# Attention phase: exponentials over pairs of PSUM banks, one output bank a head, value products eight units at a time

**Profile.** The page is one execution under the profiler, slowest core; times in us unless marked ns, Lnnn a source line. Parts: engine busy times, 40 slices in busy tenths (PEclk is TensorE's granted clock), DMA queues, the critical chain, the costliest instruction groups (busy, mean ns, idle before and its releaser), DMA issues. The chain is left out here.

```text
span 1530.6 us, 26187 instructions
## 1 busy us (share of the span) xinstructions
PE 1292.7 (84%) x7318; PEld 664.3 (43%) x7318; DVE 1010.0 (66%) x2059; ACT 734.7 (48%) x1376; POOL 180.6 (12%) x201
## 2 busy tenths in 40 slices
PE   2695895995885388889999999999999999999953
PEld 1583683783773177752333323333233332333332
DVE  4235335325334555567898878988799897998956
ACT  1331431421421111107777777777677776777710
POOL 0201201211211533320000000000000000000023
PEclk9796895885885688888999999999899999999976
DMA  5400100100100400001111011110011011110100
GB/s 104 57 2 0 49 0 0 49 0 0 49 0 0 48 4 0 0 1 16 18 18 13 6 18 18 17 14 5 18 17 17 8 11 18 17 17 6 13 4 28
DMA packets 74569, 26.12 MB, mean 17 GB/s; under 512 B 62067, under 2 KB 73763, under 8 KB 74454
## 3 DMA queue, kind: packets, MB, share of 16 engines
q1 hardware_dynamic: 74454, 24.75, 11.1%
HBM read 19.92 MB, written 4.81 MB: 16 GB/s over the span
## 5 line engine op out<-in xcount | busy, mean ns | idle before, releaser
L1088 DVE TENSOR_REDUCE mxp<-ps 128x1 f32<-128x512 f32 x1048 | 663.1, 681 | 98.8 <-PE ps L970 94.7
L1071 ACT ACTIVATE prob<-ps 128x512 f32<-128x512 f32 x1024 | 534.4, 602 | 198.9 <-PE ps L980 198.8
L970 PE MATMUL ps<-kb,qb 72*128 72x512 bf16 x1048 | 408.5, 390 | 9.9 <-issue 5.8
L980 PE MATMUL ps<-qb,kb 75*128 75x512 bf16 x1027 | 395.2, 385 | 3.0 <-ACT prob L1071 3.0
L1015 PE MATMUL ps<-prob,vh 128*32 128x512 f32 x2048 | 277.0, 613 | 0.0
L970 PEld LDWEIGHTS ps<-kb,qb 72*128 72x128 bf16 x1048 | 102.4, 98 | 349.2 <-DVE mxp L1088 229.6
L980 PEld LDWEIGHTS ps<-qb,kb 75*128 75x128 bf16 x1027 | 101.3, 99 | 83.1 <-ACT prob L1071 10.4
L695 ACT COPY lv<-ps 128x512 f32<-128x512 f32 x96 | 55.9, 585 | 96.4 <-PE ps L359 96.4
L1015 PEld LDWEIGHTS ps<-prob,vh 128*32 128x32 f32 x2048 | 40.5, 108 | 107.9 <-issue 101.1
L542 DVE TENSOR_TENSOR xs<-ps,xs 128x256 f32<-128x256 f32 x96 | 40.1, 423 | 65.3 <-PE ps L359 65.1
L1172 POOL COPY vh<-v_all 128x128 f32 x16 | 4.7, 293 | 589.8 <-PE ps L1015 574.3
(11 more groups left out here) (270 smaller groups left out, 1265.2 us busy)
## 6 DMA issues: line engine op xcount, KB each, us to landing
qb<-qk_parts SPq DMA_DIRECT2D x162, 32.0 KB
kb<-qk_parts SPq DMA_DIRECT2D x162, 32.0 KB
qk_parts<-qkparts SPq DMA_DIRECT2D x16, 192.0 KB, 2.8
bias<-rel_table SPq DMA_DIRECT2D x16, 120.0 KB
w1e<-in_ffn_w SPq DMA_DIRECT2D x8, 176.0 KB, 2.9
w3e<-in_ffn_w SPq DMA_DIRECT2D x8, 176.0 KB, 3.0
w2e<-in_ffn_w SPq DMA_DIRECT2D x8, 128.0 KB, 2.8
out<-out_res SPq DMA_DIRECT2D x4, 256.0 KB, 2.5
```

The costliest lines, as they stand in the source:

```text
L970: return mm(ps[:, MB + slot % MR, :], qb[buf][0:ROWS, f * P:(f + 1) * P], kb[buf][0:ROWS, blk * 512:(blk + 1) * 512], start=True, stop=True)
L980: return mm(ps[:, EB + (j * NU + u) % ER, :], kb[j][0:KR, kt * P:(kt + 1) * P], qb[j][0:KR, q0:q0 + 512], start=True, stop=True)
L1071: nc.scalar.activation(prob[:, u // QUAD % RING, u % QUAD, :], ps[:, EB + (j * NU + u) % ER, :], ACT.Exp).then_inc(*act_s.ends(f"e{j}.{u}"))
L1088: return v.tensor_reduce(mxp[:, h % 2, f, blk:blk + 1], ps[:, MB + slot % MR, :], AX.X, ALU.max)
```

**Old kernel.**

- median of three runs: 1534.56 us
- the profiled execution's span: 1530.6 us
- TensorE matmuls busy, whole span: 1292.7 us (84%)
- VectorE busy: 1010.0 us (66%)
- ScalarE busy: 734.7 us (48%)
- attention's steady stretch, 1000 to 1200 us: TensorE / VectorE / ScalarE busy: 197.37 / 172.72 / 143.22 us of 200
- granted TensorE clock there: 0.97

**Reference program.**

```python
def _encoder_block(x, Wq, bq, Wk, bk, Wv, bv, Wo, bo, rel_bias, W1, b1, W2, b2):
    d_batch, q_len, d = x.shape
    d_head = d // NB_HEADS
    q = x @ Wq.T + bq
    k = x @ Wk.T + bk
    v = x @ Wv.T + bv
    qm = q.reshape(d_batch * NB_HEADS, q_len, d_head)
    km = k.reshape(d_batch * NB_HEADS, q_len, d_head)
    vm = v.reshape(d_batch * NB_HEADS, q_len, d_head)
    att = jnp.einsum('nqd,nkd->nqk', qm, km)
    att = jax.nn.softmax(att, axis=-1)
    ...
    att_out = jnp.einsum('nqk,nkd->nqd', att + batch_pos, vm)
```

**Patch.** The score banks become two pairs of neighbouring banks; a unit is now two blocks (128 keys x 1024 queries) with one exponential over both. A unit therefore holds two searches, and TensorE's order becomes search, search, scores, scores. The values are multiplied after every eighth search step, for eight blocks in one go, all four query blocks of a key tile in four column groups of one output bank, which holds the whole head. So a head has one copy, one set of transposes, one reciprocal and one scaling, and no adding of halves. The three search banks also serve the transposes of the maxima and of the output. The splitting of the maxima into three bf16 parts moves from VectorE to GpSimd.

```diff
-    NU = NC * QB
-    HT = NC // 2
-    QUAD = 4
-    NV = NU // QUAD
-    ER = 3
-    MR = 3
-    EB, MB, OB = 0, ER, ER + MR
+    NS = NC * QB
+    NU = NS // 2
+    QUAD = QB // 2
+    BATCH = 2
+    NV = NU // (QUAD * BATCH)
+    SLOTS, ER = 3, 2
+    MB, EB, OB = 0, SLOTS, SLOTS + 2 * ER
...
+    def slot_uses(j):
+        uses = []
+        for s in SR:
+            uses.append(f"mx{j}.{s}")
+            uses += [f"nmT{j}"] * (s == TURN) + [f"o{j}"] * (s == TURN_OUT)
+        return uses
...
         def scores(j, u):
...
+            kt, half = divmod(u, QUAD)
+            for i in range(2):
+                q = 2 * half + i
+                ins = mm(ps[:, EB + 2 * (u % ER) + i, :], kb[j][0:KR, kt * P:(kt + 1) * P], qb[j][0:KR, q * 512:(q + 1) * 512],
+                         start=True, stop=True)
+            return ins
...
                 def values(v):
...
-                    for n in range(QUAD):
-                        kt = (QUAD * v + n) % (NU // 2) // 2
-                        ins = mm(ps[32 * n:32 * n + VW, OB + half, :], vh[:, j, kt, :], prob[:, v % RING, n, :],
-                                 start=(v % (NV // 2) == 0), stop=(v % (NV // 2) == NV // 2 - 1))
+                    for kt in range(v * BATCH, (v + 1) * BATCH):
+                        for q in range(QB):
+                            ins = mm(ps[32 * q:32 * q + VW, OB, :], vh[:, j, kt, :], prob[:, kt % RING, q, :],
+                                     start=(kt == 0), stop=(kt == NC - 1))
                     ins.then_inc(*pe_s.ends(f"av{j}.{v}"))
...
+                for s in SR:
+                    h, t = item(j, s)
...
+                    slot_free(f"mx{j}.{s}")
+                    search(h % HPT, t, slot_of(f"mx{j}.{s}")).then_inc(*pe_s.ends(f"mx{j}.{s}"))
+                    if s == TURN:
+                        slot_free(f"nmT{j}")
+                        turn_maxima(slot_of(f"nmT{j}")).then_inc(*pe_s.ends(f"mT{j}"))
+                    if s == TURN_OUT:
+                        slot_free(f"o{j}")
+                        pe.wait_ge(act_s.sem, act_s.now(f"oc{j}", m))
+                        turn_output(slot_of(f"o{j}")).then_inc(*pe_s.ends(f"oT{j}"))
+                    if s % 2:
+                        n = s // 2 + ER
...
+                        hb, ub = unit_before((j + n // NU) % HPT, n % NU)
+                        pe.wait_ge(act_s.sem, act_s.now(f"e{hb}.{ub}", m))
+                        scores((j + n // NU) % HPT, n % NU).then_inc(*pe_s.ends(f"st{j}.{n}"))
+                    if s % 8 == 7:
+                        values(s // 8)
...
-                    nc.scalar.activation(prob[:, u // QUAD % RING, u % QUAD, :], ps[:, EB + (j * NU + u) % ER, :], ACT.Exp).then_inc(*act_s.ends(f"e{j}.{u}"))
+                    nc.scalar.activation(prob[:, quad % RING, 2 * half:2 * half + 2, :], ps[:, EB + 2 * (u % ER):EB + 2 * (u % ER) + 2, :], ACT.Exp).then_inc(*act_s.ends(f"e{j}.{u}"))
...
-        split = [lambda: v.tensor_copy(nms[:, 0, :], nmT[:]),
+        split = [lambda: p_.tensor_copy(nms[:, 0, :], nmT[:]),
...
```

More of the change, by code:

```diff
@@ L830, in attention_phase @@
 def attention_phase(nc, ctx, sb, sem, ps, c, keep):
-    NU = NC * QB
-    HT = NC // 2
-    QUAD = 4
-    NV = NU // QUAD
-    ER = 3
-    MR = 3
-    EB, MB, OB = 0, ER, ER + MR
+    NS = NC * QB
[5 more added lines that the diff above has]
+    MB, EB, OB = 0, SLOTS, SLOTS + 2 * ER
     AHEAD = 24
-    LAST = NU - 1 - AHEAD
-    TURN = LAST + MR + 1
+    LAST = NS - 1 - AHEAD
+    TURN = LAST + 3
     RING = 4
-    FETCH = (NU // 2 + 2, 2)
+    FETCH, TURN_OUT = 1, 5
     NTURN = NT // HPT
     qb, kb, qk_loaded = keep["qb"], keep["kb"], keep["qk_loaded"]
-    prob = sb("prob", [P, RING, QUAD, 512], F32)
+    prob = sb("prob", [P, RING, QB, 512], F32)
     vh = sb("vh", [P, HPT, NC, VW], F32)
@@ L866, in attention_phase @@
     nmr = sb("nmr", [NC, P], F32)
-    rec = sb("rec", [P, 2, HT], F32)
-    oq = sb("oq", [P, 2, 512], F32)
-    osum = sb("osum", [P, 2, HT, DH + 1], F32)
+    rec = sb("rec", [P, QB, QB], F32)
+    oq = sb("oq", [P, 512], F32)
     max_loaded = [sem(f"max_loaded{j}") for j in range(HPT)]
     max_stored, held = sem("max_stored"), sem("held")
[L873 to L889, removed]
+    JR, SR, UR = range(HPT), range(NS), range(NU)
+    def item(j, s):
+        return (j + 1, s + AHEAD) if s <= LAST else (j + 2, s - LAST - 1)
+    def slot_uses(j):
[4 more added lines that the diff above has]
+        return uses
@@ L891, in pe_names, with slot_of, unit_before @@
+    USES = sum((slot_uses(j) for j in JR), [])
+    assert len(USES) % SLOTS == 0
+    def slot_of(use):
+        return USES.index(use) % SLOTS
+    def unit_before(j, u):
+        return divmod((j * NU + u - ER) % (HPT * NU), NU)
     def pe_names(j):
         names = []
[L893 to L900, removed]
@@ L901, in pe_names @@
-        return names
-    def output_names(j, half):
-        return [f"{n}{j}{half}" for n in ("sum", "rec", "o")]
+        for s in SR:
+            names.append(f"mx{j}.{s}")
+            names += [f"mT{j}"] * (s == TURN) + [f"oT{j}"] * (s == TURN_OUT)
+            names += [f"st{j}.{s//2+ER}"] * (s % 2)
+            names += [f"av{j}.{s//8}"] * (s % 8 == 7)
+        return names
     def dve_names(j):
         names = []
[L908 to L916, removed]
+        for s in SR:
+            names.append(f"mx{j}.{s}")
+            names += [f"nmx{j}"] * (s == LAST) + [f"nmT{j}"] * (s == TURN) + [f"rec{j}", f"o{j}"] * (s == TURN_OUT)
@@ L922, in act_names @@
             names.append(f"e{j}.{u}")
-            names += [f"oc{j}{half}" for half in range(2) if u == FETCH[half]]
+            names += [f"oc{j}"] * (u == FETCH)
         return names
@@ L928, in attention_phase @@
     act_s = Steps(sem("act_b"), sum((act_names(j) for j in JR), []))
-    pool_s = Steps(sem("pool_b"), [f"vh{j}" for j in JR])
-    first = dict(pe=sem("first_pe"), dve=sem("first_dve"))
+    pool_s = Steps(sem("pool_b"), sum(([f"vh{j}"] + [f"m{k}{j}" for k in range(4)] for j in JR), []))
+    first = dict(pe=sem("first_pe"), dve=sem("first_dve"), pool=sem("first_pool"))
     last = dict(pe=sem("last_pe"), dve=sem("last_dve"), act=sem("last_act"))
@@ L949, in _ @@
     def _(sp):
-        sp.wait_ge(first["dve"], 6)
+        sp.wait_ge(first["pool"], 4)
         load_maxima(sp, 0, 16)
@@ L956, in _ @@
                 load_head(sp, keep, m * HPT + (j + 2), (j + 2) % HPT)
-                sp.wait_ge(dve_s.sem, at(dve_s, "m3", m, j))
+                sp.wait_ge(pool_s.sem, pool_s.now(f"m3{j}", m))
                 load_maxima(sp, (j + 1) % HPT, m * (16 * HPT) + 16 * (j + 2))
@@ L968, in search, with turn_maxima, turn_output @@
         def search(buf, t, slot):
-            f, blk = tile_block(t)
-            return mm(ps[:, MB + slot % MR, :], qb[buf][0:ROWS, f * P:(f + 1) * P],
+            f, blk = divmod(t, QB)
+            return mm(ps[:, MB + slot, :], qb[buf][0:ROWS, f * P:(f + 1) * P],
                       kb[buf][0:ROWS, blk * 512:(blk + 1) * 512], start=True, stop=True)
-        def turn_maxima():
-            return nc.tensor.transpose(ps[0:NC, OB, 0:P], nmx[:], c["ident"][:])
+        def turn_maxima(slot):
+            return nc.tensor.transpose(ps[0:NC, MB + slot, 0:P], nmx[:], c["ident"][:])
         def scores(j, u):
[L978 to L983, removed]
+            kt, half = divmod(u, QUAD)
[4 more added lines that the diff above has]
+            return ins
+        def turn_output(slot):
             for t in range(4):
-                ins = nc.tensor.transpose(ps[:, OB + half, t * P:(t + 1) * P], oq[:, half, t * P:(t + 1) * P], c["ident"][:])
+                ins = nc.tensor.transpose(ps[:, MB + slot, t * P:(t + 1) * P], oq[:, t * P:(t + 1) * P], c["ident"][:])
             return ins
         pe.wait_ge(first["dve"], 1)
-        turn_maxima().then_inc(first["pe"], 1)
+        turn_maxima(2).then_inc(first["pe"], 1)
         for t in range(AHEAD):
-            if t >= MR:
-                pe.wait_ge(first["dve"], 6 + t - MR + 1)
-            search(1, t, t).then_inc(first["pe"], 1)
+            if t == 2:
+                pe.wait_ge(first["dve"], 2)
+            if t >= SLOTS:
+                pe.wait_ge(first["dve"], 2 + t - SLOTS + 1)
+            search(1, t, t % SLOTS).then_inc(first["pe"], 1)
         pe.wait_ge(max_loaded[0], 16)
@@ L1004, in _, with slot_free @@
             for j in JR:
+                def slot_free(use):
+                    k = USES.index(use)
+                    pe.wait_ge(dve_s.sem, dve_s.now(USES[k - SLOTS], m) if k >= SLOTS else dve_s.before(USES[k - SLOTS], m))
                 def values(v):
-                    half = v // (NV // 2)
-                    if v % (NV // 2) == 0:
-                        pe.wait_ge(dve_s.sem, out_done(half))
                     if v == 0:
+                        pe.wait_ge(act_s.sem, act_s.now(f"oc{j}", m))
@@ new lines, in _ @@
+                    if s % 2:
+                        n = s // 2 + ER
```

(136 more changed lines are left out.)

**Outcome.** The kernel now needs 3.2% more time.

The changed kernel took 1582.38 us (median of four runs, 1581.62 to 1583.94) against 1534.01 us for the kernel before (median of four runs): 1.0319 times the time before, 95% interval 1.0305 to 1.0334. It is slower by 48 us.

What follows compares the result with a forecast made beforehand. TensorE paced the kernel before; the ring of three search banks would bind instead. 128 periods losing 0.6 us each gave 77 us, transposes' 8 us about cancelled: 1534.6 + 77 = 1612 us, range 1570 to 1640.

Steps and rivals of the forecast that it cites:

- the search ring: Three search banks: values stop searches for about 2.0 us while VectorE can hold only three searches, 1.86 us of work.
- The direction: Whole kernel: slower by over 0.3%, chance 0.86; within 0.3%, 0.04; faster by over 0.3%, 0.10.
- one circle: Eighth search waits for the fifth reduction's bank, then two scores and values: 6.3 us for eight units against 5.7.
- The repeat: Eight units between batches of values: each of 128 periods loses 0.6 us, 77 us in all.
- One figure beside the sum: Start of the eighth search after the first: 3.7 us by the ring instead of TensorE's 3.3 us.
- What lies outside the repeats: Removed transposes give back about 8 us; turned maxima and outputs, now in the search ring, cost about as much.
- The strongest way to the other side: Eight values well under 2.0 us, reductions keep up: TensorE's shorter order alone decides, about 1508 us; faster had 0.10.
- the rest of the change: Fewer transposes and small VectorE operations, half the entries into the values: alone some 20 to 30 us off.
- The term that was too small: TensorE's entries into the values halved, with fewer transposes and small VectorE operations: perhaps 0.1 us saved per eight units.

**Why the prediction was right: the search ring, and where its sizes were off.**

**The main cause.** TensorE executes in a fixed order, and three search banks are too few to keep VectorE fed across eight values. The eighth search has to wait until the fifth reduction has freed its bank; the values come behind that search, and VectorE then has three reductions left for a stretch in which two scores (0.5 us), the values (1.86 us) and the first search after them (0.42 us) must pass. It idles 1.30 us in each repeat of eight search steps, which takes 6.18 us, where the kernel before took 5.70 us for the same work. Shown from two sides: with the reductions over half of each bank and nothing else altered the kernel took 1487.66 us in place of 1582.38; with four search banks in place of three, and the scores back in single banks and between the searches, 1488.12 us, the values still eight at a time.

**The direction and the mechanism were right.** The prediction said that TensorE paced the kernel before and that the ring would bind instead. It went round one circle: from the first search through five reductions to the eighth search, then two scores, the values and the next first search. The measured circle has the same terms in the same order.

**The repeat was over-sized by 0.12 us, mostly in the values and the reductions.** The prediction had the eighth search 3.7 us after the first, then 0.22 us for it, 0.44 us for two scores and 2.0 us for the values, twice what four take; it gave 6.3 us, though these terms add to 6.36. In the trace the eighth search's weights load 3.56 us after the first search (1151.37 to 1154.93): the reductions follow each other after 0.60 us and not 0.62 (the 2.48 us that were divided by four hold three steps of 0.60 and one full reduction of 0.68), and the search comes 0.05 us behind the fifth and not 0.1. It takes 0.23 us, the two scores 0.53, since 0.31 us pass from the last scores to the values, and the values 1.86 us (1155.69 to the next search at 1157.55): 6.18 us. Entering the values once and not twice saves 0.14 us of the 2.0 in each of 128 repeats. So a repeat loses 0.48 us and not 0.6, 61 us in all and not 77.

**One figure beside the sum was wrong.** The prediction put the eighth search at 3.3 us by TensorE's own order. In the new order it is the fourteenth product of a repeat, thirteen steps of 0.22 us or 2.9 us behind the first. So the ring holds it back by 0.7 us and not by 0.4, which agrees with the 0.72 us between 6.18 us and the 5.46 us that a repeat took with short reductions. The forecast did not suffer, because it set the circle against the 5.7 us of the kernel before.

**What lies outside the repeats was taken as even; it gave a little back.** The prediction set 8 us from the removed transposes against 8 us for the turned maxima and outputs in the search ring; no row of the kernel before gives either. A head was 46.69 us, of which sixteen old repeats were 45.6 and 1.1 us the rest; it is now 50.21 us, eight repeats being 49.44 and 0.8 us the rest. There are fewer transposes on TensorE, but the turned maxima and the turned output now take turns in the search ring. VectorE's timeline of the changed kernel shows both (L1066 is the reduction of a search, L950 the search):

```profile
1139.26 1.89 DVE L1066 TENSOR_REDUCE mxp<-ps 128x1 f32<-128x512 f32 x3 [1.05 <-PE ps L950]
...
1145.62 4.87 DVE L1066 TENSOR_REDUCE mxp<-ps 128x1 f32<-128x512 f32 x8 [1.30 <-PE ps L950]
...
1157.97 3.68 DVE L1066 TENSOR_REDUCE mxp<-ps 128x1 f32<-128x512 f32 x6 [1.30 <-PE ps L950]
...
1164.75 4.88 DVE L1066 TENSOR_REDUCE mxp<-ps 128x1 f32<-128x512 f32 x8 [1.28 <-PE ps L950]
```

The repeat with the turned maxima takes 6.36 us (1139.26 to 1145.62), the one with the output 6.78 us (1157.97 to 1164.75), against 6.18: together 0.78 us a head.

**The whole of it.** Four heads make a pass of the loop. The twelve steps from head to head within a pass took 561.8 us in the kernel before (one in three takes 47.0 us, the others 46.7) and take 602.5 us now: 40.7 us lost, 3.4 a step. The three steps that cross the loop's turn took 158.1 us and take 166.7: 8.6 us lost, 2.9 a step. Together that is 49.3 us; the spans differ by 50.4 us, the medians by 48.4. The turns lose 3.7, 2.5 and 2.5 us one by one, and not by the ring alone: behind each, after TensorE had idled some 2 us, both kernels run for 4 to 10 us at a granted clock of 0.50 (1.2 GHz), not equally long in both. Where the stretch was about equal, the first eight steps behind the turn took 10.84 us now (1103.28 to 1114.12) and 11.04 us before (1076.30 to 1087.34), so that at half speed the ring cost nothing that shows.

**Which part of the change did it.** Eight values in a row alone, put into the kernel before, made it 1547.02 us (14 us slower). The changed kernel with only its scores set between the searches again took 1559.89, so that the two scores side by side in the circle are worth 22 us of the 48. What is left between these two is 13 us. Both have a repeat of 5.96 us, but a head takes 48.49 us in the second and 47.88 us in the first: 0.61 us, 10 us in sixteen heads, lies outside the repeats. That it comes from the shared banks is read from the trace, where the repeats with the turned maxima and the turned output are the longer ones; no run changed the shared banks alone. The parts don't add in another order: values after every fourth step in the changed kernel gave 1549.99 us, still 16 to 17 above the kernel before, because the pairs alone already make the circle 2.93 us for four steps against 2.85. With one scores product less the circle would be 2.71 us by estimate (2.93 less 0.22), so the old order had some 0.14 us to spare in each four steps, and the first of the two parts to come uses it up.

**The strongest way to the other side was named, and under-sized.** If the ring did not bind, the prediction gave 1508 us. Where it did not bind, the kernel took 1488 us: a repeat fell to 5.45 or 5.46 us, and a head to 44.3 to 44.5. So the rest of the change is worth about 46 us, where the prediction had 20 to 30, and the ring took that and 48 us more. The term that was too small is the 0.1 us per eight units for entering the values once: the repeat fell by 0.24 us, 0.14 us of it in the values themselves (1.86 us against twice 1.00) and 0.09 us because the longer step from the last scores to the values (0.31 us, other products 0.22) comes once.

The Trainium skill, Perfetto Trace Analysis, section Identifying Performance Opportunities, says that the same gap repeating can mean that there is not enough PSUM for the next tile, and names the count of buffers. The trace agrees: VectorE's gap of 1.30 us before every eight reductions fell to 0.57 us with one search bank more and the scores in single banks. The gap alone does not measure the loss, though: with the reductions over half of each bank VectorE idled 2.0 us in a repeat, and the kernel was as fast (1487.66 against 1488.12 us). The same page of the Trainium skill, section Matmul Optimizations, asks that all eight PSUM banks be in use; here the change uses all eight, as the kernel before and the variant with four search banks do, and their times are 1582, 1534 and 1488 us: how the eight are shared out decided, not that they are used.

**What to carry to other kernels.**

When one engine in program order feeds another through a ring of buffers and also does long work in between, go round the whole circle: from the first item's start through the consumer's steps to the buffer that the last item ahead of the long work needs, then everything that the producer does up to the next item. If that is longer than the producer's own work, a longer batch or one more operation in front of it costs its full length each time. Here the second scores product in the circle cost 0.22 us in each repeat, and its place in the order was worth 22 us of the kernel; a bank moved from the scores into that ring, together with that order, took 94 us off.

**What the runs showed of the hardware that was not expected.**

Eight value products in a row, two for each of four column groups, take 1.86 us from their start to the next search (1155.69 to 1157.55 in the changed kernel), against 1.00 us for four (1100.57 to 1101.57 in the kernel before). An exponential over two banks has no large gain on ScalarE: one takes 1.02 us against two of 0.60, but back to back the starts lie about 0.92 us apart (two in 1.94 us), and four single ones took 2.06 us, 0.49 us from start to start. ScalarE's busy time for them fell only from 534.4 to 513.7 us (line, engine, operation, count, busy us and mean ns of one, idle before; the kernel before and the changed kernel):

```profile
L1071 ACT ACTIVATE prob<-ps 128x512 f32<-128x512 f32 x1024 | 534.4, 602 | 198.9 <-PE ps L980 198.8
L1053 ACT ACTIVATE prob<-ps 128x1024 f32<-128x1024 f32 x512 | 513.7, 1023 | 278.1 <-PE ps L961 277.2
```
